# Centring the expert weights in four parts after the last batch, setting row numbers one step earlier, and three g2 products on VectorE

## The edit

Three edits. The centring is cut into four parts of eight rows of 128 weights for each partition, one in each of steps 16 to 19, behind VectorE's write of n3; TensorE's transposes of the weights wait for the parts one by one. The addition that sets the row numbers (`dest_step`) moves on GpSimd from the front of a batch's scatter into the step before, behind the eighth scatter of the preceding batch. The product with g2 of batches 13 to 15 is made by VectorE, right ahead of the addition that uses it, and no longer by GpSimd.

```diff
@@ -288,6 +288,10 @@
 
         def live(b):
             return not isinstance(b, int) or 0 <= b < B
+
+        def by_vector(b):
+
+            return isinstance(b, int) and b >= B - 3
 
         def at_most(n, most):
             return min(n, most) if isinstance(n, int) else n
@@ -445,6 +449,11 @@
                                             n3x[0:n, par, k, t, :], None, compute_op=ALU.bypass).then_inc(sent[par], 16)
 
             def step(i, par):
+                b = i - 5
+                if live(b):
+
+                    sending = b + 1 if isinstance(b, int) else pool.snap(b + 1)
+                    need(pool, s["dest_set"], sending)
                 b = i - 2
                 if live(b):
 
@@ -452,12 +461,10 @@
                 b = i - 5
                 if live(b):
 
-                    need(pool, s["slot_i_ready"], b + 1)
-                    need(pool, s["n3_copied"], b + 1)
-                    need(pool, s["p2_ready"], b + 1)
-                    to = n3x[:, 1 - par, :, :, D + 1].bitcast(i32)
-                    nc.gpsimd.tensor_tensor(to, to, dest_step[:], ALU.add).then_inc(s["dest_set"], 1)
-                    steady(pool, s["dest_set"], b + 1)
+                    pool.wait_ge(s["consts_ready"], CONSTS)
+                    need(pool, s["slot_i_ready"], sending)
+                    need(pool, s["n3_copied"], sending)
+                    need(pool, s["p2_ready"], sending)
                     send(b, 1 - par, 0, 6)
                 b = i
                 inv_std_2h(b)
@@ -465,8 +472,14 @@
                 if live(b):
 
                     send(b, 1 - par, 6, 8)
-                b = i - 3
-                if live(b):
+                b = i - 4
+                if live(b):
+
+                    need(pool, s["n3_ready"], b + 1)
+                    to = n3x[:, par, :, :, D + 1].bitcast(i32)
+                    nc.gpsimd.tensor_tensor(to, to, dest_step[:], ALU.add).then_inc(s["dest_set"], 1)
+                b = i - 3
+                if live(b) and not by_vector(b):
 
                     if isinstance(b, int) and b == 0:
                         pool.wait_ge(s["weights_loaded"], WEIGHTS)
@@ -765,16 +778,18 @@
             def kept(b):
                 return [hkeep[:, bass.ds(b * TP + 128 * t, 128)] for t in range(NT)]
 
-            def centre():
-
-                raw = fc1T[:].rearrange("p (c n) -> p c n", n=D)
-                dve.wait_ge(s["fc_loaded"], 32)
-                dve.wait_ge(s["setup_act"], 5)
-                nc.vector.reduce_sum(fc1_sum[:], raw, AX.X).then_inc(s["fc_summed"], 1)
-                dve.wait_ge(s["fc_summed"], 1)
-                nc.vector.tensor_tensor(fc1_lift[:], fc1_b[:], fc1_sum[:], ALU.subtract).then_inc(s["fc_lifted"], 1)
-                dve.wait_ge(s["fc_lifted"], 1)
-                nc.vector.scalar_tensor_tensor(raw, fc1_lift[:].unsqueeze(2).broadcast_to([128, NE * 4, D]), 1.0 / D, raw, ALU.mult, ALU.add).then_inc(s["fc_centred"], 1)
+            def centre(part):
+
+                raw = fc1T[:].rearrange("p (c n) -> p c n", n=D)[:, 8 * part:8 * part + 8, :]
+                total, lifted = fc1_sum[:, 8 * part:8 * part + 8], fc1_lift[:, 8 * part:8 * part + 8]
+                if part == 0:
+                    dve.wait_ge(s["fc_loaded"], 32)
+                    dve.wait_ge(s["setup_act"], 5)
+                nc.vector.reduce_sum(total, raw, AX.X).then_inc(s["fc_summed"], 1)
+                dve.wait_ge(s["fc_summed"], part + 1)
+                nc.vector.tensor_tensor(lifted, fc1_b[:, 8 * part:8 * part + 8], total, ALU.subtract).then_inc(s["fc_lifted"], 1)
+                dve.wait_ge(s["fc_lifted"], part + 1)
+                nc.vector.scalar_tensor_tensor(raw, lifted.unsqueeze(2).broadcast_to([128, 8, D]), 1.0 / D, raw, ALU.mult, ALU.add).then_inc(s["fc_centred"], 1)
 
             def step(i, par):
                 b = i - 5
@@ -786,6 +801,10 @@
                 b = i - 4
                 if live(b):
 
+                    if by_vector(b):
+                        need(dve, s["n2_ready"], b + 1)
+                        n2t = n2[:].rearrange("p (t n) -> p t n", n=D)
+                        nc.vector.tensor_tensor(n2t, n2t, g2_bc[:].unsqueeze(1).broadcast_to([128, NT, D]), ALU.mult).then_inc(s["n2g_ready"], 1)
                     need(dve, s["n2g_ready"], b + 1)
                     need(dve, s["hb_ready"], b + 1)
                     hb = hkeep[:, bass.ds(b * TP, TP)]
@@ -836,10 +855,10 @@
                         need(dve, sent[par], 80 * (b - (par)))
                     normalise(b, [n3x[:, par, 0, t, 0:D] for t in range(NT)], kept(b), mv_3, rstd_3, s["h2_rstd"], s["n3_ready"])
                 b = i
-                if live(b):
-
-                    if isinstance(b, int) and b == 3:
-                        centre()
+                if isinstance(b, int) and B <= b < B + 4:
+                    centre(b - B)
+                if live(b):
+
                     need(dve, s["xs_ready"], b + 1)
                     need(dve, s["h_ready"], b)
                     nc.vector.scalar_tensor_tensor(u[:], xs[:, 0:L], ntau_k[:, bass.ds(b, 1)], xs[:, K:], ALU.mult, ALU.add).then_inc(s["u_ready"], 1)
@@ -1226,12 +1245,12 @@
             pipeline(pe, step)
 
 
-            pe.wait_ge(s["fc_centred"], 1)
-
             pe.wait_ge(s["n1_ready"], B)
             for n in range(12):
 
                 need(pe, s["fc_put"], n - 2)
+                if n < 8 and n % 2 == 0:
+                    pe.wait_ge(s["fc_centred"], n // 2 + 1)
                 for c in range(4):
                     raw = tile(fc1T, n * 4 + c) if n < 8 else tile(fc2T, (n - 8) * 4 + c)
                     last = nc.tensor.transpose(psB[:, n % 3, c * 128:(c + 1) * 128], raw, ident[:])
```

## The program it belongs to

```python
h = _L0_tok_ref(x, W, b)                        # 16 x 623 x 128
def _L0_attn_ref(src, ...):
    ...
    x = _ln(src + attn, g1, be1)
    ff = relu(x @ W1 + b1) @ W2 + b2
    return _ln(x + ff, g2, be2)                 # the product with g2
h = h + _L0_attn_ref(_layernorm(h), ...)
def _L0_ffn_ref(x, router_w, router_b, fc1_w, fc1_b, fc2_w, fc2_b):
    logits = einsum('btd,ed->bte', x, router_w) + router_b
    topk_val, topk_idx = top_k(logits, 2)
    ...
    h = einsum('btd,efd->btef', x, fc1_w) + fc1_b
    h1, h2 = split(h, 2)
    a = silu(h1) * h2
    y = einsum('bteh,edh->bted', a, fc2_w) + fc2_b
    ...
h = h + _L0_ffn_ref(_layernorm(h), ...)
```

## Baseline

| measure | value |
|---|---|
| median of three runs | 751.04 us (750.92 to 752.52) |
| profiled execution | 750.85 us, its span 748.7 us |
| TensorE busy | 640.2 us (86%) |
| VectorE busy | 558.5 us (75%) |
| GpSimd busy | 482.7 us (64%) |
| ScalarE busy | 411.2 us (55%) |
| scatter to xrows (line 444) | 160 issues, 179.4 us |
| chain that ended last | PE 32%, POOL 28%, issue 14%, DVE 9% |

### Its profile

The page is one execution under the profiler, slowest core; times in us unless marked ns, Lnnn a source line. Parts: engine busy times, 40 slices in busy tenths (PEclk is TensorE's granted clock), DMA queues, the critical chain, the costliest instruction groups (busy, mean ns, idle before and its releaser), DMA issues.

```text
span 748.7 us, 17459 instructions
## 1 busy us (share of the span) xinstructions
PE 640.2 (86%) x4785; PEld 570.4 (76%) x4785; DVE 558.5 (75%) x2173; ACT 411.2 (55%) x988; POOL 482.7 (64%) x526
## 2 busy tenths in 40 slices
PE   2559699999999999999997632799999999999980
PEld 2448588788888888888875532799999899898980
DVE  3464979898889989899954452487788788888872
ACT  1135477786677787777774312455555454545440
POOL 3011125877777877777877776277778777787773
PEclk9998899999999999999999657799999999999995
DMA  4700000111111111100311112233354645455542
GB/s 103 211 23 1 21 21 26 33 53 52 50 45 35 45 52 48 52 25 24 92 34 33 35 41 66 70 96 88 96 167 134 181 143 167 144 158 163 145 146 89
DMA packets 75934, 60.03 MB, mean 80 GB/s; under 512 B 11602, under 2 KB 69460, under 8 KB 75892
## 3 DMA queue, kind: packets, MB, share of 16 engines
q1 hardware_dynamic: 52756, 33.23, 16.7%
q0 software_dynamic: 12416, 21.20, 8.4%
q10 hardware_dynamic: 10720, 5.11, 2.3%
HBM read 32.15 MB, written 27.28 MB: 79 GB/s over the span
## 4 chain that ended last, share of the span: by engine, by line
PE 32%; POOL 28%; issue 14%; DVE 9%; ACT 3%; DMA 2%; DVEq 1%; POOLq 0%; SPq 0%; ACTq 0%
POOL yrows L492 13%; POOL xrows L444 9%; PE psC L1075 5%; PE psC L1068 5%; PE psB L1269 3%; PE psA L1269 3%; PE psC L1280 3%; POOL turns L490 2%; POOL rstd_2h L432 2%; PE psB L1216 2%; DVE stats L745 2%; ACT n L514 1%; PE psA L1051 1%; PE psB L1110 1%; PE psB L1163 1%
## 5 line engine op out<-in xcount | busy, mean ns | idle before, releaser
L444 POOL DMA_INDIRECT xrows<-n3x,slot_i x160 | 179.4, 1121 | 53.3 <-issue 39.1
L492 POOL DMA_INDIRECT yrows<-n3x,hidT x164 | 172.2, 1050 | 37.8 <-issue 25.6
L675 ACT ACTIVATE n3x<-attn,hidT 128x128 f32<-128x128 f32 x164 | 56.9, 394 | 99.9 <-DVE attn L988 99.9
L1068 PE MATMUL psC<-x1T,w 128*128 128x320 f32 x256 | 91.2, 462 | 6.5 <-ACT hidT L523 3.1
L1280 PE MATMUL psC<-tail,srcT 128*128 128x128 f32 x656 | 89.1, 279 | 6.4 <-DVE srcT L982 6.4
L1269 PE MATMUL psA<-km,fc_now 128*128 128x128 f32 x656 | 89.3, 280 | 1.9 <-issue 1.4
L1280 PEld LDWEIGHTS psC<-tail,srcT 128*128 128x128 f32 x656 | 79.6, 191 | 11.0 <-DVE srcT L982 10.1
L1269 PE MATMUL psB<-km,fc_now 128*128 128x128 f32 x656 | 87.5, 277 | 0.0
L982 DVE TENSOR_TENSOR srcT<-psB,xin 128x512 f32<-128x512 f32 x82 | 56.2, 685 | 38.8 <-ACT xin L667 20.7
L1269 PEld LDWEIGHTS psA<-km,fc_now 128*128 128x128 f32 x656 | 80.5, 193 | 5.2 <-issue 4.0
L1075 PE MATMUL psC<-w,hidT 128*128 128x128 f32 x640 | 83.2, 278 | 0.0
(11 more groups left out here) (212 smaller groups left out, 1314.3 us busy)
## 6 DMA issues: line engine op xcount, KB each, us to landing
hidT<-xrows SPq DMA_DIRECT2D x164, 65.0 KB
xin<-in_x SPq DMA_DIRECT2D x16, 375.0 KB
rk_qm<-yrows SPq DMA_DIRECT2D x8, 512.0 KB
rq_at<-yrows SPq DMA_DIRECT2D x8, 512.0 KB
yrows<-n3x,hidT POOLq DMA_INDIRECT x164, 2.5
xrows<-n3x,slot_i POOLq DMA_INDIRECT x160
out<-n ACTq DMA_DIRECT2D x8, 256.0 KB
out<-x1T ACTq DMA_DIRECT2D x8, 256.0 KB
```

The lines of the kernel that those rows point to most:

```text
L444: pool.indirect_dma_start(xrows[:, :], bass.IndirectOffsetOnAxis(slot_i[0:n, par, k, t:t + 1], 0), n3x[0:n, par, k, t, :], None, compute_o ...
L492: pool.indirect_dma_start(yrows[:, :], bass.IndirectOffsetOnAxis(xj[:, r, v, D + 1:].bitcast(i32), 0), yj[:, r, v, :], None, compute_op=AL ...
L675: last = nc.scalar.activation(yj[:, r, v, :], y_b[:, 1 - q, v, :], ACT.Copy, scale=xj[:, r, v, D:D + 1])
L1068: nc.tensor.matmul(psC[:, n % 2, 0:HALF], w1[:, (n // 2) * 128:(n // 2 + 1) * 128], x1T[:, (n % 2) * HALF:(n % 2 + 1) * HALF], start=True, ...
```

## A guess before measuring

The prediction took VectorE to bound step 3, TensorE, VectorE and GpSimd in turn steps 6 to 15, and GpSimd step 18 to the last scatter. Gains of 7.5 + 2.5 + 2 + 1.5 = 13.5 us gave 737.5 us (733.0 to 742.0).

## Timing with the edit

About level: a run takes 0.38% less time than it did.

| | before | after |
|---|---|---|
| median, 15 runs each | 750.86 us | 748.08 us |
| range | 749.47 to 752.52 us | 745.90 to 749.95 us |
| profiled execution, its span | 750.85 us, 748.7 us | 746.77 us, 745.0 us |

The ratio is 0.9962, with a 95% interval from 0.9950 to 0.9973: faster, by about 2.8 us, where 13.5 us had been forecast.

What follows compares the result with a forecast made beforehand.

Steps and rivals of the forecast that it cites:

- Step 3 gains 7.5 us: Step 3, centring taken out: TensorE regains 6.33 us of idle time and an estimated 1 to 2 us of slow restart.
- I see nothing later that would give it back: After step 3: the 7.5 us gained there is kept, as all the following steps hang on this one.
- The row numbers save 1 us a scatter, 2 us in the loop and 2.5 us at the end: Scatter front: addition and 0.81 us behind it go; 2 us over the loop, 2.5 us in the last two or three steps.
- The 0.81 us: Front of a scatter, behind the row-number addition: counted as saved with that addition, together about 1 us.
- The products save 1.5 us in step 18: Step 18: 1.54 us leaves GpSimd, where it is on the chain; VectorE's 0.8 us for it is hidden.
- The four parts of the centring cost nothing or a few tenths: Steps 16 to 19: parts of about 2.4 us each fall where VectorE waits anyway, 2.66 us in step 16, 4.57 in 19.
- The sum: Whole kernel: 7.5 + 2.5 + 2 + 1.5 = 13.5 us gained, predicting 737.5 us.
- the terms for the second and third edit: Row numbers, 2 us in the loop and 2.5 us at the end; products, 1.5 us in step 18.

## Looking back

### Why the prediction was wrong

**The main cause of the outcome.** The kernel got faster by 2.8 us, 748.08 against 750.86 us, because VectorE's centring left step 3: from step 3 to step 6 it took 65.58 us instead of 72.73 us, 7.15 us less. The pipeline's loop behind it (steps 6 to 15) gave back 3.33 us, since it came to lie four instructions further forward in VectorE's program. There the first of the moments behind the attention's statistics starts 0.22 us behind the statistics in every second step, not 0.11 us. That puts the fifth scatter of the step, an indirect DMA of GpSimd, behind the start of VectorE's operation on `km`, and it then takes 1.89 us instead of 1.34 us. VectorE waits for the inverse deviations that GpSimd computes next, 0.86 us instead of 0.21 us. Steps 6 to 16 took 227.36 us before and 230.69 us after. With four idle instructions put back ahead of the loop, and all three edits kept, they took 227.11 us and the kernel 743.92 us, ratio 0.9903. With four redundant waits taken out of the kernel before, and none of the three edits made, they took 230.75 us and the kernel 753.97 us, ratio 1.0040.

**Step 3 gains 7.5 us: right.** TensorE's wait of 6.33 us ahead of the transposes and its slow restart went away. The lead, by which the changed kernel is ahead of the kernel before, grew by 7.15 us, from 0.29 us in step 3 to 7.44 us in step 6.

**"I see nothing later that would give it back": here the mechanism failed.** The prediction looked at what depends on step 3, and not at what else deleting instructions ahead of a loop changes. The loop gave back 3.33 us; without that the gain would have been more than twice the 2.8 us measured.

**The row numbers save 1 us a scatter, 2 us in the loop and 2.5 us at the end: sized wrongly.** The 0.81 us had been read as the cost of waiting for the addition. It is the time from the last release to a first scatter, whatever released it: with the addition gone, the first scatter starts 0.79 us behind the end of VectorE's `slot_i`, the row slots (350.06 against 349.27 us), and with it 1.09 us behind. What is saved is about 0.3 us. In the loop even that is lost again, because the third scatter ends 0.77 us after VectorE's scan has ended, both in the kernel before (290.75 against 289.98 us) and with the loop back in its old place (283.41 against 282.64 us); a scatter sent earlier only stands longer. Moved alone, the row numbers shortened steps 6 to 16 by 0.20 us, and the stretch from step 16 to the last scatter from 102.09 to 100.36 us, 1.73 us where 2.5 us had been forecast. The kernel with them alone took 750.67 us against 751.87 us, at the edge of what these runs can tell (ratio 0.9984, 0.9969 to 1.0000).

**The products save 1.5 us in step 18: sized wrongly, and a cost was overlooked.** In step 17 the product had been free: GpSimd had made it by 390.34 us, and VectorE came to use it at 391.66 us. On VectorE its 0.82 us stands in the chain to the row slots, and the lead, 4.05 us where VectorE reads the attention's divisor (`z`), was 3.32 us at the end of `slot_i`. In step 18 the lead grew by 0.89 us, from 3.14 us at the start of `rstd_2h` to 4.03 us at that of `rstd`, GpSimd's operations around the product. That is mostly the 1.54 us of the product less the addition of the row numbers, which now stands there. It starts inside VectorE's product, at 426.33 us, and takes 0.75 us, to just behind the product's end (427.01 us); with the row numbers moved alone it takes 0.22 us there. The two kernels that differ in the products alone took 747.63 us (with) and 748.31 us (without), which is no difference that these runs can tell.

**The four parts of the centring cost nothing or a few tenths: about right.** With the centring moved alone, the stretch from step 16 to the last scatter took 102.55 us against 102.09 us. A part took 2.66 to 2.68 us there, not 2.4 us. What grew beside the parts are scatters: one that meets a part's last operation takes 1.11 to 1.28 us in that kernel, and 1.39 to 1.53 us in the changed one, instead of 0.96 us. That these scatters are the 0.46 us was not tested.

**The sum.** With the loop in its old place the three edits bring 7.4 us, 743.92 us against 751.34 us, not 13.5 us. So two errors add up. The larger, about 6 us, is the size of the terms for the second and third edit: they were to bring 6 us together. In the trace with the loop in its old place steps 6 to 16 are 0.25 us shorter than before and the stretch from there to the last scatter 1.20 us, and the second stage, from the last scatter to the end, takes 1.47 us longer (287.21 against 285.74 us), which no run explains. The smaller, about 4 us by the times and 3.33 us by the traces, is the loop's loss, and its price was in no row of the kernel before. The profiled spans of the two kernels differ by 3.7 us, and the traces add up to it: 0.29 us ahead of the centring, 7.15 us from step 3 to step 6, a loss of 3.33 us in the loop, 0.64 us from there to the last scatter, and a loss of 1.05 us in the second stage. Whether the 0.81 us belonged to the addition or to the scatter could not be told there either, since every batch's first scatter stood behind an addition; what its removal saves should have been given as a range from 0.3 to 1 us.

### What to carry to other kernels

When engines in a loop meet within tenths of a microsecond, any edit ahead of the loop, even a deletion, can move its instructions and with them its pace, as four instructions of VectorE did here. Before a change is judged, compare the loop's own length between the two traces, and put idle instructions in place of what was removed to tell the edit's gain from the shift. And a wait that is named after the instruction ahead of it is not saved by removing that instruction, if the engine needs the time to start the next one.

### What was not expected of the hardware

- A start that is 0.12 us late, at one instruction of a loop, cost 0.65 us in the pair of steps in which it lies (45.80 against 45.15 us). Four kernels have the gap and no added delay: the changed one, the same with the row numbers put back to the front of the scatter, the one with the centring alone moved, and the kernel before with four waits fewer. In them steps 6 to 16 took 230.69 to 230.78 us; in the three without the gap 227.11 to 227.36 us.
- Why the instruction is late at one place and not four places further on stays open. It is number 472 in VectorE's program where it is late and 476 where it is not; the loop's body is 264 instructions long, and the instruction comes about 4.5 us behind the jump back (278.24 against 273.73 us in the changed kernel). In the first pass, which no jump back precedes, it is late by more: 0.45 us behind the statistics. That the fetch of instructions is behind it is a guess: no run here was made on it. The Trainium skill says in "Runtime: NRT & Kernel Launch", section "Instruction fetch mechanics", that an engine's instructions are refilled in blocks of 256, mostly hidden, and that a taken branch to a place outside the two blocks at hand costs a fetch. Neither of the two places is at the edge of such a block, though the body lies across one (512), so these runs neither confirm nor refute that it is a refill.
- A scatter that GpSimd starts while VectorE runs an operation with two inputs from SBUF seems to stand until that has ended: 1.89 us instead of 1.34 us with `km`, behind whose end it ends by 1.22 us, and 1.48 us instead of 0.96 us with the scan, behind whose end it ends by 0.77 us. If the scatter starts 0.01 to 0.04 us behind `km`, it takes 1.34 us, and it is VectorE's operation that is a little longer (0.87 to 0.89 us instead of 0.83 us); at 0.05 us behind, in the kernel with four instructions added, the scatter took 1.98 us. The Trainium skill says in "SBUF — State Buffer", section "Who interferes with whom", that a VectorE instruction with two SBUF inputs contends with a GpSimd instruction that reads SBUF, and that issue order decides who blocks; the traces agree, with these numbers.
